# One DMA queue reordered tile by tile in a three-layer interaction network with a top tower

## The chip, the cores and the metric

The kernel runs on one core of one Trainium2 chip. The metric is the device time of one launch in microseconds (us); lower is better. Engines are named as in the profile: PE (TensorE), PEld (its weight loads), DVE (VectorE), ACT (ScalarE), POOL (GpSimd) and SP (SyncE), whose queue issues nearly all transfers. Everything is computed in float32.

## The reference

For 1024 rows, 24 embedding tables of width 16 are looked up. Three interaction layers follow, each an outer product of the embeddings with the last layer's result, contracted with a weight; the sums over the 16 columns, with 16 dense features beside them, go through a three-layer tower.

```python
e = jnp.stack([tbl_0[ids[:, 0]], ..., tbl_23[ids[:, 23]]], axis=1)      # 1024 x 24 x 16
Xk = e
for W in (W0, W1, W2):                                                  # each to 64 channels
    Wr = W.reshape(24, Xk.shape[1], 64)
    Xk = jnp.einsum('bfd,bhd,fho->bod', e, Xk, Wr)
    outs.append(Xk.sum(axis=2))
h = jnp.concatenate(outs + [dense_ctx], axis=1)
h = jnp.maximum(h @ W_top1 + b_top1, 0.0)
h = jnp.maximum(h @ W_top2 + b_top2, 0.0)
y = h @ W_top3
```

## The kernel before

The 1024 rows are cut into 8 tiles of 128 rows and 16 units of 64 rows, so tile t holds units 2t and 2t+1. A unit's data is 64 rows by 16 columns, 1024 elements along the free axis. Four units make a group, for which the tower runs.

POOL gathers a tile's 24 tables one after the other (`gather`, L177) into `x0_rows`, two buffers. After every third gather it runs a memset of 768 columns as a pause (L191), and each gather also waits for a count of DVE products (L194). SP writes the finished tile to DRAM with `store_tile` (L212) and reads it back in three layouts, each of which repeats rows over partitions: `load_a` (three loads of 512 KB, A), `load_c` (two of 512 KB, C; the third third of C is copied on ACT, `copy_c`) and `load_quarters` (96 KB). `wait_stored` (L164) holds SP until a tile's store has landed.

For a unit u the first layer is `cross1(u, i)`: three DVE products Z = A * C (L324), each contracted on PE into the bank `ps_x1`. ACT copies that bank to `x1_sb` (`copy_x1`, L533); this is the unit's x1. The second layer is `cross2(u, n)`, n from 0 to 11: twelve DVE products Z = A * B (L334), each contracted on PE into `ps_x2`. B is x1 repeated over partitions. Its first quarter is made on PE (`make_b(u, 0)`); the other three are loaded by SP from `x1_sb` (`load_b`, L234, six transfers of 256 KB) and copied to PSUM by ACT (`copy_b`, L550). `load_b(u, k)` waits until x1 of the unit has been copied and until ACT has copied quarter k of the unit before. The third layer is `turn_x2`, `turn_x0`, `spread_x0`, `sum_g` and `copy_g`; the tower's matmuls are strewn into the slots by `tower` (L467).

Each engine runs a program of slots, written out by hand: slot u holds the twelve steps of `cross2(u, n)`, and at the step that `x1_at(u)` names (L41) the three of `cross1(u + 1, i)`. Before, that is step 6 in slots 0 and 1 and step 0 in all others. Between the engines stand semaphores alone. Five Z buffers lie between DVE and PE; A has three sets of buffers, C two, B one and x1 two.

SP is one queue, taken in the order of the program: an issue that waits holds all behind it. In its loop (L267 to L293) stand, unit by unit: C(u), A(u), B(u-1), for odd u the store of the next tile, quarters(u). For even u, C(u) waits for the store of its tile.

Of the kernel before, what the change touches and what calls it, by code (L numbers as in the profile page):

```python
# [10 lines left out]
BATCH, F, D, H, DENSE = 1024, 24, 16, 64, 16  # L11
M1, M2 = 512, 256
TILE_ROWS = 128
TILES = BATCH // TILE_ROWS

UNITS = 2 * TILES
W = 4
# [2 lines left out]
COLS = ROWS_U * D  # L20
HALF = COLS // 2
RB = 8
PAUSE = 768
KB = HALF // 128
FR, HR = 8, 16
NI, NJ = F // FR, H // HR
NP2 = NI * NJ
# [6 lines left out]
AS = 3  # L34
WARM = (40, 16, 16, 4)

BURST = 3
PER_SLOT = NI + NP2


def x1_at(u):  # L41

    return NP2 // 2 if u < 2 else 0


def made_x1(u, i):
# [18 lines left out]
def cin_tower(nc, dense_t, ids, tables, w0a, w0b, w1, w2, wt1, bt1, wt2, bt2, wt3, ident, mask, pick, out):  # L65
# [4 lines left out]
    with ctx:  # L70
# [88 lines left out]
        def after(engine, semaphore, count):  # L159

            if count > 0:
                engine.wait_ge(semaphore, count)
# [10 lines left out]
        @block.gpsimd  # L173
        def _(pool):
            pool.wait_ge(ids_in, 16)

            def gather(t, f, landed):  # L177
                pool.indirect_dma_start(  # L178
                    out=x0_rows[t % 2][:, f * D:(f + 1) * D], out_offset=None, in_=tables[f],
                    in_offset=bass.IndirectOffsetOnAxis(ap=ids_sb[:, t * F + f:t * F + f + 1], axis=0),  # L180
                ).then_inc(landed, 16)

            for f in range(F):
                gather(0, f, gathered_part[f // FR])
            pool.wait_ge(part_stored[NI - 1], 16)
            for t in range(1, TILES):
                if t >= 2:
                    wait_stored(pool, t - 2)
                for f in range(F):
                    if f % BURST == 0:  # L190
                        pool.memset(pause_sb[:, :], 0.0).then_inc(paused, 1)  # L191
                        pool.wait_ge(paused, (F * (t - 1) + f) // BURST + 1)

                    after(pool, z_ready, PER_SLOT * (2 * t - 5) + 2 * PER_SLOT * f // F)  # L194
                    gather(t, f, gathered[t % 2])

        @block.sync
        def _(sp):
# [65 lines left out]
            load_quarters(0)  # L264
            load_quarters(1)

            for u in range(2, UNITS):  # L267

                if u == 2:
                    for k in range(NJ - 1):  # L270
                        load_b(u - 1, k)
                    store_tile(1)
                if u % 2 == 0:
                    wait_stored(sp, u // 2)
                sp.wait_ge(z_ready, made_x1(u - 2, NI - 1))
                for i in range(NI - 1):
                    load_c(u, i)
                for i in range(NI):
                    if u >= AS:
                        sp.wait_ge(z_ready, made_x2(u - AS, NP2 - NI + i))  # L280
                    load_a(u, i)
                if u > 2:
                    for k in range(NJ - 1):
                        load_b(u - 1, k)
                if u % 2 == 1 and u + 1 < UNITS:
                    store_tile((u + 1) // 2)
                sp.wait_ge(x0_turned, u - 1)
                load_quarters(u)
                if u == W - 1:
                    for dst, src in ((w2_sb[:, :, :], w2), (wt1a_sb[:, :], wt1[0]), (wt1b_sb[:, :], wt1[1]),  # L290
                                     (wt2_sb[:, :, :], wt2), (wt3_sb[:, :], wt3), (bt1_sb[:, :], bt1),
                                     (bt2_sb[:, :], bt2), (dense_sb[:, :], dense_t)):
                        sp.dma_start(dst, src).then_inc(tower_in, 16)  # L293
            for k in range(NJ - 1):
                load_b(UNITS - 1, k)
            sp.wait_ge(y_ready, GROUPS)
            sp.dma_start(out, y_sb[:, :]).then_inc(y_stored, 16)
            sp.wait_ge(y_stored, 16)
# [1 line left out]
        @block.vector  # L300
        def _(dve):
            dve.wait_ge(mask_in, 16)
            for e in range(2):
                for k in range(2 * KB):
                    nc.vector.tensor_copy(x0_diag[e][:, k, F, :], mask_sb[:, :])
                last = nc.vector.memset(x0_diag[e][:, :, F + 1, :], 0.0)
                nc.vector.memset(x0_quarters[e][QUARTERS * F:128, :], 0.0)
            last.then_inc(diag_fixed, 1)

            dve.wait_ge(w0_in, 32)  # L310
            nc.vector.tensor_tensor(w0s_sb[:, :, :], w0_sb[:, :, :], w0m_sb[:, :, :], ALU.add)\
                .then_inc(w0_ready, 1)

            def cross1(u, i):
                s = made_x1(u, i) - 1
                dve.wait_ge(A_in[u % AS][i], 16 * (u // AS + 1))
                if i < NI - 1:
                    dve.wait_ge(C_in[u % 2][i], 16 * uses(u))
                elif u == 0:
                    dve.wait_ge(c2_in, 32)  # L320
                else:
                    dve.wait_ge(c_copied, 2 * u)
                after(dve, z_used, s - ZR + 1)
                nc.vector.tensor_tensor(Z[s % ZR][:, :], A[u % AS][i][:, :], C[u % 2][i][:, :], ALU.mult).then_inc(z_ready, 1)  # L324

            def cross2(u, n):
                s, j, i = made_x2(u, n) - 1, n // NI, n % NI
                if i == 0:
                    if u == 0 or j == 0:
                        dve.wait_ge(b_made, made_b(u, j))  # L330
                    else:
                        dve.wait_ge(b_copied, (NJ - 1) * (u - 1) + j)
                after(dve, z_used, s - ZR + 1)
                nc.vector.tensor_tensor(Z[s % ZR][:, :], A[u % AS][i][:, :], ps_b[j % 2][:, :], ALU.mult)\  # L334
                    .then_inc(z_ready, 1)

            def sum_x1(u):
                dve.wait_ge(x1_copied, u + 1)
                nc.vector.tensor_reduce(
                    z1_q[:, u * ROWS_Q:(u + 1) * ROWS_Q],  # L340
                    x1_sb[u % 2][:, :].rearrange("p (b d) -> p b d", d=D), AX.X, ALU.add)\
                    .then_inc(z1_ready, 1)

            for i in range(NI):
                cross1(0, i)
            sum_x1(0)
            for u in range(UNITS):
                for n in range(NP2):
                    if n == x1_at(u) and u + 1 < UNITS:
                        for i in range(NI):  # L350
                            cross1(u + 1, i)
                    cross2(u, n)
                    if n == x1_at(u) + 4 and u + 1 < UNITS:
                        sum_x1(u + 1)

        def mm(out, lhsT, rhs, start=True, stop=True):
            return nc.tensor.matmul(out, lhsT, rhs, start=start, stop=stop)  # L357
# [2 lines left out]
        def _(pe):  # L360
# [105 lines left out]

            def tower(g, w, n):  # L467

                if w == 0 and n in (8, 9, 10):
                    at = 4 * (n - 8)  # L470
                    sum_z3(g, range(at, at + F // 6))
                if w == 1 and n in (1, 5, 8):
                    sum_h1(g, (1, 5, 8).index(n))
                if (w, n) == (2, 1):
                    sum_h1(g, 3)
                if (w, n) == (2, 8):
                    sum_h2(g, 0)
                if (w, n) == (3, 1):
                    sum_h2(g, 1)
                if (w, n) == (3, 8):  # L480
                    sum_y(g)

            def slot(u):
                g, w = u // W, u % W
                if u == W:
                    pe.wait_ge(tower_in, 16 * 8)
                for n in range(NP2):
                    if n == x1_at(u) and u + 1 < UNITS:
                        for i in range(NI):
# [9 lines left out]
                        sum_g(u - 1, n // 2 - 1)  # L499
                    if n == 7:  # L500
                        turn_x0(u)
                        if u + 1 < UNITS:
                            make_b(u + 1, 0)
                    if g > 0:
                        tower(g - 1, w, n)

            pe.wait_ge(ident_in, 16)
            pe.wait_ge(part_stored[1], 16)
# [23 lines left out]
        def _(act):  # L532
# [94 lines left out]
            def slot(u):  # L627
# [3 lines left out]
                towers = g > 0  # L631
                if u > 0:
                    copy_x2(u - 1)
                if 2 <= u < UNITS - 1:
                    copy_x1(u + 1)
                if u > 0:
                    copy_x2_rows(u - 1)
                    copy_b(u, 1)
                if towers and w == 1:
# [4 lines left out]
                    relu_h2(g - 1, 1)  # L644
                if u > 0:
                    copy_g(u - 1, 0)
                    copy_b(u, 2)
                    copy_g(u - 1, 1)
                if u == 1:
                    copy_c(2)  # L650
                if u < 2:
                    copy_x1(u + 1)
                elif u + 2 < UNITS:
                    copy_c(u + 2)
                if towers and w == 0:
                    copy_z12(g - 1)
                if towers and w == 1:
                    relu_h1(g - 1, 1)
                spread_x0(u)
# [5 lines left out]
                    relu_h2(g - 1, 0)  # L665
                if towers and w == 3:
                    copy_y(g - 1)
                if u + 1 < UNITS:
                    copy_b(u + 1, 0)
                if u == 1:  # L670
                    copy_c(3)

            act.wait_ge(mask_in, 16)

# [68 lines left out]
```

## Time and profile before

| | us |
|---|---|
| time, median of 3 runs (lowest to highest) | 416.53 (415.58 to 420.79) |
| the profiled execution's own time | 417.1 |
| its span in the trace | 415.3 |
| PE busy | 340.3 |
| DVE busy | 288.1 |
| ACT busy | 188.7 |

The profiled execution has 1.8 us outside the traced span and lies 0.6 us above the median. The trace gives one execution; busy time of PE includes the overlap of pipelined matmuls. The DMA queue of SP moved 71.66 of the 73.61 MB.

### The profile page before, as it was taken

What the parts mean: (1) busy time and instruction counts of PE and PEld (TensorE: products, weight loads), DVE (VectorE), ACT (ScalarE), POOL (GpSimd) and SP (SyncE); (2) the same over time, 40 slices, a digit from 0 to 9 for tenths busy, and PEclk for the clock granted to TensorE, in tenths of its full rate; (3) what the DMA queues carried; (4) which work ended last, traced back from release to release, by engine and by line L of the source; (5) the groups of instructions that cost most, each with busy time, mean ns of one, the idle gap of its engine ahead of it and who ended that gap; (6) DMA issues with size and microseconds to landing.
All of it is one profiled execution on the core that took longest, in us unless ns stands there. A gap on an engine that the chain in (4) does not pass through costs nothing.

```text
span 415.3 us, 5869 instructions
## 1 busy us (share of the span) xinstructions
PE 340.3 (82%) x2184; PEld 146.8 (35%) x2184; DVE 288.1 (69%) x277; ACT 188.7 (45%) x337; POOL 238.0 (57%) x252
## 2 busy tenths in 40 slices
PE   0044899539396899979999999899989989999966
PEld 0043422202041333434444344434342444344353
DVE  2001399229493999787979896989698979897500
ACT  1000025323335474638454746574556386645543
POOL 5775887888888887888788888888800000000000
PEclk9999699958789899969999999999999999999999
DMA  3355946499699997999899979998999699750000
GB/s 102 72 111 113 228 98 158 88 232 243 151 236 230 254 261 151 233 250 252 144 229 243 253 150 239 248 242 159 232 248 240 161 248 247 188 153 2 1 2 0
DMA packets 59262, 73.61 MB, mean 177 GB/s; under 512 B 31489, under 2 KB 36609, under 8 KB 59234
## 3 DMA queue, kind: packets, MB, share of 16 engines
q1 hardware_dynamic: 53090, 71.66, 74.1%
q0 software_dynamic: 6144, 1.59, 3.3%
q8 instruction: 17, 0.28, 0.3%
q14 instruction: 11, 0.09, 0.1%
HBM read 48.05 MB, written 1.58 MB: 119 GB/s over the span
## 4 chain that ended last, share of the span: by engine, by line
PE 34%; DMA 27%; DVE 14%; POOL 12%; issue 7%; ACT 3%; SPq 2%; ACTq 0%; DVEq 0%; POOLq 0%
PE ps_x L357 21%; DMA B_sb<-x_sb 18%; DVE Z L334 12%; POOL x_rows L178 11%; PE ps_tower L357 6%; DMA A<-x_scratch 6%; PE ps_turn L357 3%; DVE Z L324 2%; PE ps_b L357 2%; PE ps_turn L402 2%; POOL pause_sb L191 1%; DMA x_scratch<-x_rows 1%; DMA x_rows<-tbl,ids_sb 1%; SPq L243 1%; ACT x_sb L562 1%
## 5 line engine op out<-in xcount | busy, mean ns | idle before, releaser
L178 POOL DMA_INDIRECT x_rows<-tbl,ids_sb x192 | 195.6, 1019 | 59.2 <-issue 33.8
L334 DVE TENSOR_TENSOR Z<-A,ps_b 128x1024 f32<-128x1024 f32 x192 | 220.7, 1214 | 6.7 <-PE ps_x L357 5.8
L357 PE MATMUL ps_x<-Z,w_sb 128*64 128x512 f32 x768 | 186.1, 604 | 1.3 <-ACT x_sb L562 0.7
L324 DVE TENSOR_TENSOR Z<-A,C 128x1024 f32<-128x1024 f32 x48 | 58.4, 1224 | 89.9 <-DMA A<-x_scratch 39.4
L357 PEld LDWEIGHTS ps_x<-Z,w_sb 128*64 128x64 f32 x768 | 50.0, 138 | 80.9 <-issue 51.2
L357 PE MATMUL ps_x<-Z,w0s_sb 128*64 128x512 f32 x192 | 52.5, 665 | 31.4 <-DVE Z L324 31.3
L557 ACT COPY ps_b<-B_sb 128x1024 f32<-128x1024 f32 x45 | 45.9, 1020 | 34.1 <-DMA B_sb<-x_sb 31.2
L574 ACT ACTIVATE x_diag<-ps_turn,mask_sb 128x192 f32<-128x192 f32 x128 | 50.6, 605 | 10.8 <-PE ps_turn L410 10.7
L191 POOL MEMSET pause_sb<- 128x768 f32 x56 | 42.3, 756 | 3.6 <-DMA x_scratch<-x_rows 3.6
L538 ACT COPY x_sb<-ps_x 128x512 f32<-128x512 f32 x16 | 9.4, 588 | 69.6 <-PE ps_x L357 69.6
L357 PEld LDWEIGHTS ps_x<-Z,w0s_sb 128*64 128x64 f32 x192 | 13.1, 146 | 64.6 <-issue 33.6
L363 PE MATMUL ps_tower<-id_sb 128*128 128x128 f32 x76 | 13.2, 350 | 26.4 <-DMA x_scratch<-x_rows 26.4
L357 PEld LDWEIGHTS ps_turn<-x_diag,x_rows 128*64 128x64 f32 x512 | 26.1, 137 | 18.9 <-issue 17.1
L587 ACT COPY G<-ps_turn 128x416 f32<-128x416 f32 x32 | 16.2, 505 | 35.9 <-PE ps_turn L357 34.9
L547 ACT COPY C<-C 64x1024 f32<-64x1024 f32 x15 | 15.7, 1044 | 36.7 <-DMA C<-x_scratch 32.7
L357 PE MATMUL ps_turn<-x_diag,x_rows 128*64 128x104 f32 x512 | 28.4, 253 | 1.3 <-ACT x_rows L567 0.7
L363 PEld LDWEIGHTS ps_tower<-id_sb 128*128 128x128 f32 x76 | 12.1, 186 | 29.7 <-issue 29.7
L357 PE MATMUL ps_b<-x_sb,pick_sb 64*128 64x512 f32 x76 | 21.2, 638 | 0.2 <-ACT x_sb L538 0.2
L402 PE MATMUL ps_turn<-id_sb,x_sb 128*128 128x128 f32 x64 | 11.4, 305 | 9.8 <-ACT x_sb L562 9.8
L357 PE MATMUL ps_tower<-h,wt_sb 128*64 128x256 f32 (+1 forms) x128 | 17.4, 380 | 1.1 <-ACT h L620 0.6
L402 PEld LDWEIGHTS ps_turn<-id_sb,x_sb 128*128 128x128 f32 x64 | 7.3, 150 | 24.2 <-ACT x_sb L562 17.7
L548 ACT COPY C<-C 64x1024 f32<-64x1024 f32 x15 | 15.7, 1044 | 0.4
(38 smaller groups left out, 135.8 us busy)
## 6 DMA issues: line engine op xcount, KB each, us to landing
A<-x_scratch SPq DMA_DIRECT2D x48, 512.0 KB, 12.6
B_sb<-x_sb SPq DMA_DIRECT2D x90, 256.0 KB, 12.6
C<-x_scratch SPq DMA_DIRECT2D x32, 512.0 KB, 12.5
x_rows<-tbl,ids_sb POOLq DMA_INDIRECT x192, 2.6
x_quarters<-x_scratch SPq DMA_DIRECT2D x16, 96.0 KB
x_scratch<-x_rows SPq DMA_DIRECT2D x7, 192.0 KB, 9.1
w_sb<-w SPq DMA_DIRECT2D x2, 384.0 KB, 4.0
C<-x_scratch SPq DMA_DIRECT2D x2, 256.0 KB
```

What stands on the lines that cost most here:

```text
L178: pool.indirect_dma_start(out=x0_rows[t % 2][:, f * D:(f + 1) * D], out_offset=None, in_=tables[f], in_offset=bass.IndirectOffsetOnAxis(ap ...
L191: pool.memset(pause_sb[:, :], 0.0).then_inc(paused, 1)
L324: nc.vector.tensor_tensor(Z[s % ZR][:, :], A[u % AS][i][:, :], C[u % 2][i][:, :], ALU.mult).then_inc(z_ready, 1)
L334: nc.vector.tensor_tensor(Z[s % ZR][:, :], A[u % AS][i][:, :], ps_b[j % 2][:, :], ALU.mult)\
L357: return nc.tensor.matmul(out, lhsT, rhs, start=start, stop=stop)
L363: nc.tensor.transpose(ps_tower[:, 0:128], id_sb[:, :], id_sb[:, :])
L402: last = nc.tensor.transpose(ps_turn[:, 128 * k:128 * (k + 1)], x2_sb[:, 128 * k:128 * (k + 1)], id_sb[:, :])
L547: nc.scalar.copy(c[NI - 1][0:64, :], c[1][64:128, :]).then_inc(c_copied, 1)
L548: nc.scalar.copy(c[NI - 1][64:128, :], c[0][0:64, :]).then_inc(c_copied, 1)
L557: nc.scalar.copy(ps_b[(k + 1) % 2][:, :], B_sb[k][:, :]).then_inc(b_copied, 1)
L574: last = nc.scalar.activation(x0_diag[u % 2][:, :, 0:F, b].rearrange("p (h k) f -> p k h f", k=2), ps_turn[:, 0:256].rearrange("p (k f h) ...
L587: nc.scalar.copy(G[:, :, at:at + ROWS_Q].rearrange("p j (k b) -> p k j b", b=RB), ps_turn[:, 0:KB * J3 * RB].rearrange("p (k j b) -> p k j ...
```

## The change

SP's loop goes by tiles. For tile t, with u = 2t: store, wait for it, C(u), A(u), C(u+1), quarters(u), B(u), A(u+1), quarters(u+1), B(u+1). B of the odd unit is thus issued ahead of the next tile's store. `x1_at` becomes 6 in even slots and 9 in odd ones (in slot 1 after the last step). POOL's pause stands ahead of every gather and fills 288 columns, and the gathers no longer wait for DVE. PE, DVE and ACT follow: `make_b(u + 1, 0)` of odd slots moves to step 10, `sum_x1(u)` into its own slot, `copy_x1` and `copy_c` to later places in ACT's slot, and some tower pieces to the front of PE's slot. Every instruction and every transfer stays; none is added but POOL's memsets (168 of 288 columns in place of 56 of 768).

```diff
-PAUSE = 768
+PAUSE = 288
...
-BURST = 3
+BURST = 1
...
 def x1_at(u):
-    return NP2 // 2 if u < 2 else 0
+    return NP2 if u == 1 else 9 if u % 2 == 1 else NP2 // 2
...
-                    after(pool, z_ready, PER_SLOT * (2 * t - 5) + 2 * PER_SLOT * f // F)
                     gather(t, f, gathered[t % 2])
...
-            for u in range(2, UNITS):
...
+            load_all_b(1)
+            for t in range(1, TILES):
+                u = 2 * t
+                store_tile(t)
+                wait_stored(sp, t)
+                load_all_c(u)
+                load_all_a(u)
+                load_all_c(u + 1)
+                sp.wait_ge(x0_turned, u - 1)
+                load_quarters(u)
+                load_all_b(u)
+                load_all_a(u + 1)
+                sp.wait_ge(x0_turned, u)
+                load_quarters(u + 1)
+                load_all_b(u + 1)
+                if t == 1:
...
-                    if n == x1_at(u) + 4 and u + 1 < UNITS:
-                        sum_x1(u + 1)
+                    if n == 1 and u > 0:
+                        sum_x1(u)
...
-                        if u + 1 < UNITS:
-                            make_b(u + 1, 0)
+                    if n == (7 if u % 2 == 0 else 10) and u != 1 and u + 1 < UNITS:
+                        make_b(u + 1, 0)
```

`load_all_c`, `load_all_a` and `load_all_b` hold the loops and waits that stood in the old loop. The eight loads of tower weights still stand in the round of tile 1, now behind B(3) and ahead of the store of tile 2.

On SP, around a store in the middle of the run, the names are the buffers: C00 and C01 and A00 to A02 belong to the even unit there, A20 to A22 to the odd unit before it, x1_sb0 and x1_sb1 to an even and an odd unit. Before:

```order
L221 DMA A22<-x0_scratch 128x1x1024
L243 DMA B_sb0<-x1_sb0 128x1x512 x2
L243 DMA B_sb1<-x1_sb0 128x1x512 x2
L243 DMA B_sb2<-x1_sb0 128x1x512 x2
L210 DMA x0_scratch<-x0_rows1 128x24x16
L248 DMA x0_quarters1<-x0_scratch 96x1x256
L226 DMA C00<-x0_scratch 128x1x1024
L226 DMA C01<-x0_scratch 128x1x1024
L221 DMA A00<-x0_scratch 128x1x1024
L221 DMA A01<-x0_scratch 128x1x1024
L221 DMA A02<-x0_scratch 128x1x1024
L243 DMA B_sb0<-x1_sb1 128x1x512 x2
```

And now, from the same load of the odd unit on:

```order
L220 DMA A22<-x0_scratch 128x1x1024
L247 DMA x0_quarters1<-x0_scratch 96x1x256
L242 DMA B_sb0<-x1_sb1 128x1x512 x2
L242 DMA B_sb1<-x1_sb1 128x1x512 x2
L242 DMA B_sb2<-x1_sb1 128x1x512 x2
L209 DMA x0_scratch<-x0_rows1 128x24x16
L225 DMA C00<-x0_scratch 128x1x1024
```

Between the last A load of the odd unit and the first B load made from that unit's x1 stood three B loads of the even unit, the store, a load of quarters, two of C and three of A; now one load of quarters stands there.

On DVE, for one slot in the middle of the run, L324 are the products of the first layer, L334 those of the second and L339 the sum of x1. Before:

```order
L324 TENSOR_TENSOR Z<-A,C 128x1024 x3
L334 TENSOR_TENSOR Z<-A,ps_b 128x1024 x5
L339 TENSOR_REDUCE z_q<-x_sb 128x32
L334 TENSOR_TENSOR Z<-A,ps_b 128x1024 x7
```

Now, from the middle of an even slot to the middle of the next even one:

```order
L330 TENSOR_TENSOR Z<-A,C 128x1024 x3
L340 TENSOR_TENSOR Z<-A,ps_b 128x1024 x8
L345 TENSOR_REDUCE z_q<-x_sb 128x32
L340 TENSOR_TENSOR Z<-A,ps_b 128x1024 x7
L330 TENSOR_TENSOR Z<-A,C 128x1024 x3
L340 TENSOR_TENSOR Z<-A,ps_b 128x1024 x5
L345 TENSOR_REDUCE z_q<-x_sb 128x32
L340 TENSOR_TENSOR Z<-A,ps_b 128x1024 x4
```

The distance from one first layer to the next was twelve second-layer products everywhere; now it is fifteen from an even slot to the odd one and nine from there to the next even one.

## Rows read from the trace of the kernel before

**Rows 1.** Page, part 1: busy us, share of the span, instructions.

```profile
PE 340.3 (82%) x2184; PEld 146.8 (35%) x2184; DVE 288.1 (69%) x277; ACT 188.7 (45%) x337; POOL 238.0 (57%) x252
```

**Rows 2.** Windows: us, busy us per engine, PE clock, DMA share, GB/s.

```profile
core 0: us, PE busy (x) PEld busy (x) DVE busy (x) ACT busy (x) POOL busy (x), PEclk, DMA share, GB/s
65.30:71.60 6.30, 5.61 (x26) 1.55 (x24) 6.30 (x7) 4.77 (x10) 4.84 (x7) 1.00 0.95 250
...
117.00:120.00 3.00, 3.00 (x30) 1.43 (x28) 3.00 (x4) 0.66 (x2) 2.39 (x3) 1.00 1.00 332
178.00:185.00 7.00, 5.56 (x18) 2.40 (x20) 6.14 (x7) 3.35 (x5) 5.51 (x7) 0.51 1.06 251
240.00:244.50 4.50, 4.50 (x32) 1.81 (x30) 4.50 (x6) 2.08 (x3) 3.62 (x5) 1.00 0.41 52
244.50:280.00 35.50, 33.92 (x251) 15.28 (x248) 30.77 (x28) 22.53 (x42) 28.76 (x32) 1.00 1.04 242
280.00:285.00 5.00, 5.00 (x30) 2.05 (x28) 5.00 (x6) 2.47 (x4) 4.12 (x5) 1.00 0.72 78
```

**Rows 3.** Timeline of SP's queue, one tile: start, duration, issue, count.

```profile
232.16 0.36 SPq L210 DMA_DIRECT2D x_scratch<-x_rows  x1
...
242.94 1.19 SPq L226 DMA_DIRECT2D C<-x_scratch  x2
...
262.42 7.17 SPq L243 DMA_DIRECT2D B_sb<-x_sb  x6
269.74 0.49 SPq L210 DMA_DIRECT2D x_scratch<-x_rows  x1
...
283.82 1.19 SPq L226 DMA_DIRECT2D C<-x_scratch  x2
```

**Rows 4.** Timeline of SP's queue, first tiles.

```profile
64.04 4.76 SPq L243 DMA_DIRECT2D B_sb<-x_sb  x6
75.10 0.37 SPq L210 DMA_DIRECT2D x_scratch<-x_rows  x1
78.89 1.19 SPq L226 DMA_DIRECT2D C<-x_scratch  x2
...
97.04 3.78 SPq L243 DMA_DIRECT2D B_sb<-x_sb  x6
```

**Rows 5.** Timeline of DVE: last product of cross1 for units 2, 4 and 14.

```profile
93.22 1.23 DVE L324 TENSOR_TENSOR Z<-A,C 128x1024 f32<-128x1024 f32 x1 [1.29 <-DMA A<-x_scratch]
...
136.22 1.22 DVE L324 TENSOR_TENSOR Z<-A,C 128x1024 f32<-128x1024 f32 x1 [0.99 <-DMA A<-x_scratch]
...
338.86 1.23 DVE L324 TENSOR_TENSOR Z<-A,C 128x1024 f32<-128x1024 f32 x1 [0.70 <-DMA A<-x_scratch]
```

**Rows 6.** Timeline of PE: two full slots' starts, and waits with what follows.

```profile
179.44 1.12 PE L402 MATMUL ps_turn<-id_sb,x_sb 128*128 128x128 f32 x4 [2.36 <-ACT x_sb L562]
180.48 3.68 PE L357 MATMUL ps_x<-Z,w_sb 128*64 128x512 f32 x8
...
261.96 0.66 PE L402 MATMUL ps_turn<-id_sb,x_sb 128*128 128x128 f32 x4 [1.49 <-ACT x_sb L562]
...
278.50 2.75 PE L357 MATMUL ps_x<-Z,w0s_sb 128*64 128x512 f32 x12
...
297.71 1.89 PE L357 MATMUL ps_x<-Z,w0s_sb 128*64 128x512 f32 x8
```

**Rows 7.** Timeline of POOL, gathers of tile 1, and one group of its lines.

```profile
38.89 0.94 POOL L178 DMA_INDIRECT x_rows<-tbl,ids_sb  x1 [0.30 <-issue]
...
41.09 0.75 POOL L191 MEMSET pause_sb<- 128x768 f32 x1
42.11 1.17 POOL L178 DMA_INDIRECT x_rows<-tbl,ids_sb  x1 [0.27 <-POOL pause_sb L191]
...
L733 POOL MEMSET const-float32-1.0<- 128x1 f32 x1 | 0.1, 104 | 0.0
```

**Rows 8.** Groups by line: busy us, mean ns of one, idle before.

```profile
L538 ACT COPY x_sb<-ps_x 128x512 f32<-128x512 f32 x16 | 9.4, 588 | 69.6 <-PE ps_x L357 69.6
```

More of the change, by code:

```diff
@@ L265, in _, with load_all_c @@
             load_quarters(1)
-            for u in range(2, UNITS):
[L269 to L274, printed above, removed]
+            def load_all_c(u):
                 sp.wait_ge(z_ready, made_x1(u - 2, NI - 1))
@@ L277, in _, with load_all_a @@
                     load_c(u, i)
+            def load_all_a(u):
                 for i in range(NI):
@@ L281, in _, with load_all_b @@
                     load_a(u, i)
[L282 to L286, printed above, removed]
+            def load_all_b(u):
+                for k in range(NJ - 1):
+                    load_b(u, k)
+            load_all_b(1)
[6 more added lines that the diff above has]
+                load_all_c(u + 1)
                 sp.wait_ge(x0_turned, u - 1)
                 load_quarters(u)
-                if u == W - 1:
+                load_all_b(u)
[4 more added lines that the diff above has]
+                if t == 1:
                     for dst, src in ((w2_sb[:, :, :], w2), (wt1a_sb[:, :], wt1[0]), (wt1b_sb[:, :], wt1[1]),
@@ L293, in _ @@
                         sp.dma_start(dst, src).then_inc(tower_in, 16)
-            for k in range(NJ - 1):
-                load_b(UNITS - 1, k)
             sp.wait_ge(y_ready, GROUPS)
@@ L347, in _ @@
             for u in range(UNITS):
-                for n in range(NP2):
+                for n in range(NP2 + 1):
                     if n == x1_at(u) and u + 1 < UNITS:
@@ L351, in _ @@
                             cross1(u + 1, i)
-                    cross2(u, n)
-                    if n == x1_at(u) + 4 and u + 1 < UNITS:
-                        sum_x1(u + 1)
+                    if n < NP2:
+                        cross2(u, n)
+                    if n == 1 and u > 0:
+                        sum_x1(u)
         def mm(out, lhsT, rhs, start=True, stop=True):
@@ L467, in tower @@
             def tower(g, w, n):
-                if w == 0 and n in (8, 9, 10):
-                    at = 4 * (n - 8)
+                if w == 0 and n in (6, 8, 9):
+                    at = 4 * (6, 8, 9).index(n)
                     sum_z3(g, range(at, at + F // 6))
-                if w == 1 and n in (1, 5, 8):
-                    sum_h1(g, (1, 5, 8).index(n))
-                if (w, n) == (2, 1):
+                if w == 1 and n in (-1, 5, 8):
+                    sum_h1(g, (-1, 5, 8).index(n))
+                if (w, n) == (2, -1):
                     sum_h1(g, 3)
@@ L477, in tower @@
                     sum_h2(g, 0)
-                if (w, n) == (3, 1):
+                if (w, n) == (3, -1):
                     sum_h2(g, 1)
@@ L486, in slot @@
                     pe.wait_ge(tower_in, 16 * 8)
+                if g > 0:
+                    tower(g - 1, w, -1)
                 for n in range(NP2):
@@ L501, in slot @@
                         turn_x0(u)
-                        if u + 1 < UNITS:
-                            make_b(u + 1, 0)
+                    if n == (7 if u % 2 == 0 else 10) and u != 1 and u + 1 < UNITS:
+                        make_b(u + 1, 0)
                     if g > 0:
                         tower(g - 1, w, n)
+                if u == 1:
+                    for i in range(NI):
+                        cross1(u + 1, i)
+                    make_b(u + 1, 0)
             pe.wait_ge(ident_in, 16)
@@ L633, in slot @@
                     copy_x2(u - 1)
-                if 2 <= u < UNITS - 1:
-                    copy_x1(u + 1)
-                if u > 0:
                     copy_x2_rows(u - 1)
@@ L646, in slot @@
                     copy_g(u - 1, 0)
+                    if u % 2 == 0:
+                        copy_c(u + 1)
                     copy_b(u, 2)
                     copy_g(u - 1, 1)
[L649 to L654, printed above, removed]
+                    if u % 2 == 1 and u + 1 < UNITS:
+                        copy_c(u + 1)
                 if towers and w == 0:
                     copy_z12(g - 1)
+                if u % 2 == 0:
+                    copy_x1(u + 1)
                 if towers and w == 1:
@@ L667, in slot @@
                     copy_y(g - 1)
+                if u % 2 == 1 and u + 1 < UNITS:
+                    copy_x1(u + 1)
                 if u + 1 < UNITS:
                     copy_b(u + 1, 0)
-                if u == 1:
-                    copy_c(3)
             act.wait_ge(mask_in, 16)
```

## The prediction

> **What bounds the kernel now.** I began with busy time. PE is busy 82% of the span, DVE 69% [rows 1], so PE looks like the bound. PE's own floor comes from its timeline: the first-layer matmuls of two neighbouring slots start at 278.50 and 297.71 with no wait in between [rows 6], 19.2 us a slot, 38.4 us a tile. That is what a tile costs when nothing is late.
>
> The next view, SP's queue, gives the real pace of a tile. C of a tile's first unit, right behind a store, is issued at 242.94 and again at 283.82 [rows 3], 40.9 us; over five tiles DVE's last product of cross1 goes from 136.22 to 338.86 [rows 5], 202.6 / 5 = 40.5 us. So a tile takes about 2 us more than PE needs. The reader is to see in the windows what fills it. From 244.50 to 280.00 the DMA share is 1.04 at 242 GB/s; on both sides lie 4.5 and 5.0 us at 52 and 78 GB/s, the store and the wait for it [rows 2]. The queue moves 35.5 us at a flat rate, then stands nearly dry for 4.5 to 5 us, then starts again: 40.0 to 40.5 us. The store issued at 269.74 lets C go only at 283.82, 14.1 us later, since all that was queued ahead of it has to drain first [rows 3]. In steady state the queue is the bound, with PE close behind. A change that moves the same bytes gains at most the dry stretch, and each new dry stretch adds to the tile.
>
> Two things the old order did badly show too: ACT's and PE's waits for B that was queued behind C and A, such as PE's 1.49 us before 261.96 [rows 6], and DVE's waits for A of about 1 us each [rows 5]. They cost nothing beyond the queue's pace.
>
> **The change part by part.** All sums are against the profiled execution, 415.3 us of span plus 1.8 around it, 0.6 above the median.
>
> *Order of the queue.* In a tile x1 must be made twice, and B(u) and B(u+1) wait for it. Before, B(u) was issued with C and A of the next unit queued ahead, so the wait cost no bandwidth. Now B(u) has C(u+1) ahead of it: two of 512 KB, 1.05 MB / 242 GB/s = 4.3 us, against the chain of x1, which is one product of 1.23 [rows 5], a third of 2.75 = 0.9 of matmul [rows 6], 0.59 of copy [rows 8] and some 0.3 of handoffs, 3.0 us, and 1.3 from issue to data (64.04 to 65.30 [rows 2, 4]). 4.3 against 4.3: between 0 and 1 us dry, I take 0.3.
>
> B(u+1) has nothing ahead but 96 KB of quarters, 0.4 us, because the last A(u+1) load, on which x1(u+1) depends, is the last large thing in the queue. Dry time is 3.0 + 1.3 = 4.3 us each tile. From below it is 1.3 (the start of data alone, should the chain shrink to nothing), from above 6.2 (matmul at half clock and a busy ACT); I take 4.3, worked from rows of this very chain. While SP waits there, the odd unit's B, the next store and everything of the next tile stand behind it. DVE can't close the gap: it waits for A(u+1) itself.
>
> The stretch at the store stays: store, wait, C, as before. B ahead of it instead of behind changes who waits, not how long the queue is dry; I count 0.
>
> The step from the old pace: 40.6 + 4.3 + 0.3 = 45.2 us a tile. A second road, link by link, is C issue to last A, 78.89 to 93.22, 14.3; to B issue at 97.04, 3.8 [rows 4, 5]; start of data 1.3; B 6.3 [rows 2]; A(u+1), 1.57 MB at 242, 6.5; chain 3.0; B(u+1) 1.3 + 6.3; store and restart 75.10 to 78.89, 3.8 [rows 4]: 46.6. The two bracket what I use.
>
> *Clock.* From 178.00 to 185.00 the granted clock was 0.51, the 1.2 GHz level; in it lies PE's wait of 2.36 us before 179.44, and eight matmuls behind that took 3.68 us [rows 2, 6]. Before, such waits are seldom. With 45 us of queue against 38.4 of PE, some 7 us a tile PE waits, mostly before cross1 of a tile's first unit, and the chain of x1 that sets the queue's pace then runs its matmul at 1.9 instead of 0.9 us. I add 1.0 per tile, none from below, 4 from above (a whole first layer and half a slot's start at half clock). So 46.2 us a tile, 42 to 50.
>
> The Trainium skill weighs on this (TensorE: Matmul & The Clock Gate, "HAM oscillation — how this bites in real kernels"): a kernel whose compute between transfer waits is short has its clock taken back in every tile, not once. The trace agrees with that after 179.44; by the rule every tile would start slow, and the sum would gain the 4 us above instead of 1.
>
> *Late x1.* `x1_at` of 9 in odd slots puts three products later, where A arrives later anyway; 6 in even slots fits A(u+1). In slot 1 six products move ahead of cross1(2) into DVE's wait for A. All of it is hidden behind the queue, so 0. Without that cover it would be worth the odd wait for A, some 3 us a tile.
>
> *Pauses.* Plain gathers stand 0.94 + 0.30 apart; with a pause 0.94 + 0.75 + 0.27 [rows 7]. A triple is 2 x 1.24 + 1.96 = 4.4, a tile 35.5. A memset of 288 columns lies between 0.10 (one column) and 0.75 (768); on the line through both it is 0.35 [rows 7], the pitch 1.56, a tile 37.4. Tile 1 is on the path: its store is 1.6 to 1.9 us later, I take 1.6 (bounds -4, were it 0.10, and +11, were it 0.75; the nearer row by size decides). Behind each new pause only POOL's own gathers stand. Later tiles have 46 us for 37.4, and without the wait for DVE they start early: 0. ACT, PE and tower moves change no work: 0 while the queue is the bound.
>
> *Sum.* cross1(2) ends its loads at 93.22 + 1.6 = 94.8. The first tile round also holds the tower weights, 1.41 MB at 332 GB/s [rows 2] = 4.3: 46.2 + 4.3 = 50.5. Five more rounds are 231.0. That is cross1(14) at 376.3. Before, 415.3 - 338.86 = 76.4 us [rows 5] followed; nine second-layer products and one sum are now done ahead of it, 9 x 1.14 + 0.6 = 10.9, which leaves 65.5. Span 441.8, plus 1.8: **444 us**.
>
> **The rivals.** *The loads aren't at their limit* (ends faster). If 242 GB/s were no ceiling of the queue but the pace at which SP was let issue, a looser order would move more. For it: the weights went at 332 GB/s [rows 2]. Against it: B alone, with an empty queue, went at 250, and 35 us on end at 242 with share 1.04 has no dips. At 332 the 35.5 us become 25.9, the tile is PE's 38.4, and the sum 94.8 + 42.7 + 192 + 65.5 + 1.8 = 397. The Trainium skill speaks for this rival (DMA: Bandwidth & Descriptors, "Where 436 GB/s comes from"): it gives about 358 GB/s as the limit of a core's loads from DRAM and 435 from SBUF. No row of this case comes near 435, and the loads that repeat rows stay near 242 to 250, so the trace disagrees as far as it goes.
>
> *The dry time is made up* (no change). The gathers' transfers, uneven finishing of the 16 engines and B no longer late could swallow the 4.3 us, so that the tile stays at 40.6 to 41. For it: PE's waits of 1.5 us vanish. Against: they were not the bound. 94.8 + 45.2 + 204 + 65.5 + 1.8 = 411.
>
> *Half clock everywhere* (slower still). PE falls to 1.2 GHz after each tile's wait and then becomes late itself through cross2 of the first slot: 50 us a tile. For it: 178 to 185. Against: PE has 7 us of slack to recover. 94.8 + 54.3 + 250 + 65.5 + 1.8 = 466. It decides once the slow stretch lasts from one cross1 to the next.
>
> **How the numbers follow.** The queue dry once more per tile: 0.77. Its own range, 42.8 to 49 us a tile, is 93.2 + 47.1 + 214 + 65.5 + 1.8 = 422 to 94.8 + 53.3 + 245 + 65.5 + 1.8 = 460. Loads not at their limit 0.06, made up 0.08, half clock everywhere 0.09. I give 423 to 462: above and below it about 0.2 is left out. Measured against 416.5, and with about 2% as what a measurement of this kernel can tell from no change, faster (below 408) has 0.06, within 2% 0.08, slower (above 425) 0.86.
>
> **What would show it.** Right: the windows of the changed kernel have two low stretches per tile, one at the store and a new one of 4 us between the last A landing and B of the odd unit; SP's waits for the copy of x1 grow by some 4 us a tile; DVE's waits at cross1 of odd units are for A; clocks near 0.5 after the longest waits; C issues about 46 us apart; tile 1 stored near 77. Wrong: a single low stretch per tile, or a rate well above 250 GB/s while A and C move, or PE without waits at 38 us a tile.

## The result, and the profile of the changed kernel

The changed kernel takes 463.63 us (median of 10 runs, 459.36 to 466.9) against 417.06 us before (10 runs, 411.8 to 422.9): ratio 1.1148, 95% interval 1.1093 to 1.1204, so 11% slower. The sign was as forecast; 444 was 20 us short, and the range ended at 462. The profiled execution took 460.4 us, with a span of 458.5.

The page's busy line answers to [rows 1]: the work is the same, the span longer.

```profile
PE 357.8 (78%) x2184; PEld 144.5 (32%) x2184; DVE 289.5 (63%) x277; ACT 188.3 (41%) x337; POOL 259.1 (57%) x364
```

SP's queue in one tile of the changed kernel (start, duration, issue, count; compare [rows 3]):

```profile
233.55 1.19 SPq L225 DMA_DIRECT2D C<-x_scratch  x2
234.78 2.14 SPq L220 DMA_DIRECT2D A<-x_scratch  x3
236.97 1.58 SPq L225 DMA_DIRECT2D C<-x_scratch  x2
...
251.24 4.77 SPq L242 DMA_DIRECT2D B_sb<-x_sb  x6
256.05 2.15 SPq L220 DMA_DIRECT2D A<-x_scratch  x3
...
269.59 5.38 SPq L242 DMA_DIRECT2D B_sb<-x_sb  x6
275.01 0.60 SPq L209 DMA_DIRECT2D x_scratch<-x_rows  x1
281.38 1.19 SPq L225 DMA_DIRECT2D C<-x_scratch  x2
```

There are two long gaps in the issues, 239 to 251 and 259 to 270, and each ends with B: SP stands before the wait for x1. From C to C this tile took 47.8 us, where 40.9 stood before [rows 3]. The same tile in windows cut at those places (us, busy us per engine, clock, DMA share, GB/s; compare [rows 2]):

```profile
core 0: us, PE busy (x) PEld busy (x) DVE busy (x) ACT busy (x) POOL busy (x), PEclk, DMA share, GB/s
235.00:250.80 15.80, 11.79 (x78) 4.16 (x76) 8.31 (x8) 7.71 (x15) 13.45 (x17) 1.00 1.03 236
250.80:253.20 2.40, 2.35 (x10) 0.53 (x10) 2.04 (x2) 0.41 (x1) 2.04 (x3) 1.00 0.49 113
253.20:265.20 12.00, 9.63 (x62) 3.81 (x60) 8.70 (x8) 5.07 (x7) 10.10 (x15) 0.86 1.00 255
265.20:271.20 6.00, 6.00 (x48) 2.45 (x43) 5.91 (x6) 3.96 (x8) 4.91 (x9) 1.00 0.14 34
271.20:277.20 6.00, 6.00 (x54) 3.17 (x52) 6.00 (x6) 3.51 (x10) 5.12 (x8) 1.00 1.00 248
277.20:282.90 5.70, 5.70 (x42) 2.44 (x38) 5.46 (x6) 3.59 (x6) 3.46 (x5) 1.00 0.53 53
```

Where the queue moves it moves at the old pace, 236 to 255 GB/s. It is now dry three times a tile instead of once: at B of the even unit (113 GB/s), at B of the odd unit (34) and, as before, at the store (53). Measured by what 242 GB/s would have moved, the three cost 2.4 x (1 - 113/242) = 1.3, 6.0 x (1 - 34/242) = 5.2 and 5.7 x (1 - 53/242) = 4.5 us; before, the one cost 3.4 to 3.5 [rows 2]. The sizes over five tiles stand further down.

SP's waits by cause (us in total, times, longest), the changed kernel first, then the kernel before:

```profile
SPq L242 <- ACT x_sb L552: 181.0, 15, 19.2
SPq L225 <- DMA x_scratch<-x_rows: 38.8, 9, 5.7
```

```profile
SPq L243 <- ACT x_sb L538: 40.0, 9, 19.7
SPq L240 <- ACT ps_b L557: 34.0, 7, 5.4
SPq L243 <- ACT ps_b L557: 28.9, 14, 5.2
SPq L226 <- DMA x_scratch<-x_rows: 15.2, 7, 3.3
```

SP's wait for x1 grew from 40.0 to 181.0 us, 20 us a tile where the prediction said some 4. Its waits for ACT's copies out of the one B buffer (`ps_b`), 34.0 and 28.9 us before, are gone: x1 now comes so late that the B before it has been copied. A long wait of SP alone costs nothing, as what is queued keeps moving; it costs what it lasts longer than the queue has work. The places on DVE that answer to [rows 5], the last product of cross1 for units 2, 4, 6 and 14:

```profile
95.98 1.23 DVE L330 TENSOR_TENSOR Z<-A,C 128x1024 f32<-128x1024 f32 x1 [0.87 <-DMA A<-x_scratch]
...
149.06 1.23 DVE L330 TENSOR_TENSOR Z<-A,C 128x1024 f32<-128x1024 f32 x1 [1.30 <-DMA A<-x_scratch]
...
199.04 1.23 DVE L330 TENSOR_TENSOR Z<-A,C 128x1024 f32<-128x1024 f32 x1 [1.40 <-DMA A<-x_scratch]
...
391.97 1.22 DVE L330 TENSOR_TENSOR Z<-A,C 128x1024 f32<-128x1024 f32 x1 [1.03 <-DMA A<-x_scratch]
```

### The profile page after: what moved, and what is told of

It reads as the page before. It is cut to its first block, busy times and chain, and to the rows that moved or that the text cites. A ratio compares the mean times of both kernels' runs of the same rounds, so it can differ in the third digit from the quotient of the medians.

```text
span 458.5 us, 5938 instructions
## 1 busy us (share of the span) xinstructions
PE 357.8 (78%) x2184; PEld 144.5 (32%) x2184; DVE 289.5 (63%) x277; ACT 188.3 (41%) x337; POOL 259.1 (57%) x364
## 4 chain that ended last, share of the span: by engine, by line
PE 35%; DMA 32%; POOL 12%; DVE 9%; issue 7%; SPq 3%; ACT 1%; DVEq 0%; POOLq 0%; ACTq 0%
DMA A<-x_scratch 25%; PE ps_x L364 22%; POOL x_rows L179 10%; PE ps_tower L364 6%; DVE Z L340 6%; PE ps_b L364 3%; DMA x_scratch<-x_rows 3%; DVE Z L330 2%; POOL pause_sb L192 2%; DMA B_sb<-x_sb 2%; PE ps_turn L364 2%; PE ps_turn L409 2%; DMA x_rows<-tbl,ids_sb 1%; SPq L242 1%; SPq L301 1%
## 5 line engine op out<-in xcount | busy, mean ns | idle before, releaser
L179 POOL DMA_INDIRECT x_rows<-tbl,ids_sb x192 | 199.7, 1040 | 57.4 <-POOL pause_sb L192 46.2
L364 PE MATMUL ps_x<-Z,w_sb 128*64 128x512 f32 x768 | 196.8, 630 | 2.0 <-ACT x_sb L576 0.7
L364 PE MATMUL ps_x<-Z,w0s_sb 128*64 128x512 f32 x192 | 58.0, 705 | 45.2 <-DVE Z L330 44.7
L364 PEld LDWEIGHTS ps_x<-Z,w_sb 128*64 128x64 f32 x768 | 50.5, 143 | 96.1 <-issue 57.8
L192 POOL MEMSET pause_sb<- 128x288 f32 x168 | 59.1, 352 | 5.2 <-DMA x_scratch<-x_rows 5.1
L364 PEld LDWEIGHTS ps_x<-Z,w0s_sb 128*64 128x64 f32 x192 | 12.1, 150 | 81.4 <-DVE Z L330 48.8
L364 PEld LDWEIGHTS ps_turn<-x_diag,x_rows 128*64 128x64 f32 x512 | 26.2, 137 | 19.5 <-issue 17.7
L370 PE MATMUL ps_tower<-id_sb 128*128 128x128 f32 x76 | 11.4, 316 | 26.5 <-DMA x_scratch<-x_rows 26.5
L561 ACT COPY C<-C 64x1024 f32<-64x1024 f32 x15 | 15.6, 1043 | 37.8 <-DMA C<-x_scratch 37.6
L409 PE MATMUL ps_turn<-id_sb,x_sb 128*128 128x128 f32 x64 | 11.9, 314 | 18.7 <-ACT x_sb L576 15.0
L370 PEld LDWEIGHTS ps_tower<-id_sb 128*128 128x128 f32 x76 | 10.5, 166 | 29.7 <-issue 29.7
L581 ACT COPY x_rows<-ps_turn 128x512 f32<-128x512 f32 x16 | 9.4, 585 | 17.6 <-PE ps_turn L409 16.9
```

Of the source, the lines that this page charges most:

```text
L179: pool.indirect_dma_start(out=x0_rows[t % 2][:, f * D:(f + 1) * D], out_offset=None, in_=tables[f], in_offset=bass.IndirectOffsetOnAxis(ap ...
L370: nc.tensor.transpose(ps_tower[:, 0:128], id_sb[:, :], id_sb[:, :])
L409: last = nc.tensor.transpose(ps_turn[:, 128 * k:128 * (k + 1)], x2_sb[:, 128 * k:128 * (k + 1)], id_sb[:, :])
L561: nc.scalar.copy(c[NI - 1][0:64, :], c[1][64:128, :]).then_inc(c_copied, 1)
```

## The experiments

The theory was: the queue is the bound, and it runs dry two more times a tile while SP waits for x1. The rivals were the new order on DVE, PE and ACT by itself, the pauses, and PE's clock. The kernel before ran beside every run; it took 416.64 to 418.33 us. Ratios are to it.

**The queue alone, both ways.** The first run puts SP's old loop back into the changed kernel, the second puts the new loop into the kernel before.

```diff
 # e1_old_queue: the changed kernel
-            for t in range(1, TILES):
...
+            for u in range(2, UNITS):
...
 # e2_new_queue: the kernel before
-            for u in range(2, UNITS):
...
+            for t in range(1, TILES):
...
```

> The changed kernel with SP's old order of issues put back, all else as changed (late x1, single pauses, ACT and PE order). Queue theory (SP's queue runs dry two more times per tile, at B of the even and at B of the odd unit): back to the kernel before, 418 us (408 to 430), C issues of a tile's first unit about 41 us apart. Rival, compute order (the late places of x1 and the order of ACT and PE make the time): stays above 450. Rival, pauses: stays above 450.

> The kernel before with nothing but SP's new order of issues. Queue theory: 460 us (445 to 475), two new stretches per tile in which the transfers stand below 130 GB/s. Rival, compute order: about 417. Rival, pauses: about 417.

Measured: 452.15 us (ratio 1.0874, 1.0765 to 1.0983) and 497.67 us (1.2016, 1.1886 to 1.2146). Both expectations of the queue theory missed. The first run came out as its rivals said (above 450), the second far from theirs (417). The four combinations:

| | old order on the engines | new order on the engines |
|---|---|---|
| old queue | 417 | 452 |
| new queue | 498 | 464 |

So neither part alone makes the loss. The new queue costs 80 us with the old order on the engines and 12 with the new one; the new order on the engines costs 35 us with the old queue and saves 34 with the new one. The right column holds all of it, late x1, the moves on ACT and PE and the new pauses; late x1 by itself was not run. The first run's trace shows why putting the old order of the queue back didn't help. SP's queue there, and the windows:

```profile
224.51 1.18 SPq L225 DMA_DIRECT2D C<-x_scratch  x2
225.73 3.09 SPq L220 DMA_DIRECT2D A<-x_scratch  x3
250.66 4.93 SPq L242 DMA_DIRECT2D B_sb<-x_sb  x6
```

```profile
226.00:238.00 12.00, 7.87 (x38) 3.17 (x36) 5.64 (x6) 3.44 (x5) 9.83 (x16) 0.73 1.07 237
238.00:252.00 14.00, 14.00 (x90) 5.36 (x88) 10.55 (x9) 8.16 (x15) 11.83 (x18) 0.99 0.60 133
```

C and A of the odd unit are queued ahead of B, as before, but x1 of the even unit is now made at step 9 of the slot and not at step 0. SP waits from 228.8 to 250.66, and what was queued is used up first: 14.0 x (1 - 133/242) = 6.3 us are dry. It is the same loss as in the changed kernel, by another cause: the queue is dry whenever x1 comes later than the bytes ahead of its B last. The theory stands, but "the order of the queue" was too narrow a name for it; the place of x1 is the other half.

The second run is 38 us over its expectation by a wait that the theory left out. With x1 early, SP may ask for B before ACT has copied the last B out of the one buffer, and the issue stops between the quarters:

```profile
SPq L240 <- ACT ps_b L564: 75.3, 12, 10.6
SPq L243 <- ACT ps_b L564: 52.2, 26, 3.6
```

```profile
244.12 1.19 SPq L226 DMA_DIRECT2D C<-x_scratch  x2
...
261.67 8.69 SPq L243 DMA_DIRECT2D B_sb<-x_sb  x6
270.41 2.10 SPq L221 DMA_DIRECT2D A<-x_scratch  x3
...
283.69 7.89 SPq L243 DMA_DIRECT2D B_sb<-x_sb  x6
...
298.06 1.19 SPq L226 DMA_DIRECT2D C<-x_scratch  x2
```

The two B issues of this tile last 3.9 and 2.5 us longer than in the changed kernel (8.69 for 4.77, 7.89 for 5.38), and A and the store behind them go out that much later. Together that is 6.4 us; from C to C this tile took 53.9 us against 47.8, 6.1 more.

**The pauses.** The changed kernel with the gathers of before.

```diff
-PAUSE = 288
+PAUSE = 768
...
-BURST = 1
+BURST = 3
...
+                    after(pool, z_ready, PER_SLOT * (2 * t - 5) + 2 * PER_SLOT * f // F)
                     gather(t, f, gathered[t % 2])
```

> The changed kernel with the old gathers: a pause of 768 columns before every third one, and the wait for DVE. Queue theory: 461 us, at most 3 us less than the changed kernel since tile 1 is stored 1 to 3 us earlier (458 to 466). Rival, pauses (single pauses and gathers without the wait slow the loads in every tile): 430 or less.

Measured: 465.91 us (1.1174, 1.1028 to 1.132), the changed kernel's time within the intervals, and as the queue theory expected. The pauses and the gathers' wait play no part in the loss that this run could tell, some 6 us. With the old queue they were not put back.

**The clock.** The changed kernel with transposes on PE ahead of cross1 of the even units.

```diff
+                    if u >= 4 and u % 2 == 0:
+                        for _ in range(16):
+                            nc.tensor.transpose(ps_x1[:, 0:128], id_sb[:, :], id_sb[:, :])
                 pe.wait_ge(z_ready, s + 1)
```

> The changed kernel with 16 transposes on PE ahead of cross1 of every even unit from 4 on (some 2 us of work, in PE's wait, into the bank that cross1 overwrites), so that PE is busy while it waits. Queue theory alone: no gain, 462 to 468 us. Rival, clock (the half clock after that wait costs 1 to 4 us a tile): 445 to 457 us, and the granted clock of the run rises from 0.926 towards 0.96.

Measured: 457.75 us (1.0998, 1.0879 to 1.1117), with a granted clock of 0.941 for the span where the changed kernel has 0.926. The time lies between the two expectations, the interval overlaps that of the changed kernel, and the profiled span is 458.9 against 458.5: inconclusive. The middle of the gain is 6 us; the two intervals allow anything from none to some 14. The traces say more. In the changed kernel the chain from the last product of cross1 to B's issue, for an even unit, in a tile at full clock and in one at the 1.2 GHz level:

```profile
248.22:251.24 3.02, 1.69 (x8) 0.40 (x8) 3.02 (x3) 0.58 (x1) 2.69 (x3) 1.00 1.02 220
296.90:300.81 3.91, 3.49 (x12) 0.74 (x10) 3.91 (x4) 0.58 (x1) 3.37 (x5) 0.50 0.66 137
```

The chain takes 3.0 us at full clock and 3.9 at half. For the even units 4 to 14 it is 3.9 in three of six tiles, those from 149.06, 199.04 and 296.90. With the transposes it is still 3.9 and 3.8 in two of six, so the run changed little of what it was to test.

**Is the queue dry, and how long?** Useless loads were put where it should be dry, into spare buffers: three per tile in the changed kernel, and three in the kernel before, where the queue should be full. `load_spare`, whose body is not printed here, loads 512 KB of the tile's rows.

```diff
 # e6_spare_after
+                load_spare(t, 0)
                 load_all_b(u)
...
+                load_spare(t, 1)
+                load_spare(t, 2)
                 load_all_b(u + 1)
 # e7_spare_before
                     load_a(u, i)
+                if u % 2 == 1:
+                    for i in range(3):
+                        load_spare(u // 2, i)
```

> The changed kernel with three useless loads of 512 KB per tile, one ahead of B of the even unit and two ahead of B of the odd unit, into spare buffers that nothing reads: 1.57 MB, 6.5 us of transfer a tile at 242 GB/s. Queue theory (about 2.4 and 5.5 us dry at those two places): nearly free, 464 to 476 us. Rival, the loads' rate itself bounds the changed kernel: +6.5 us for each of 7 tiles, 505 to 512.

> The kernel before with the same three useless loads per tile, behind A of the odd unit. Queue theory (the queue is full there, so bytes are time): +6.5 us for each of 7 tiles less what PE hides, 455 to 465 us. Rival, PE or the chain of waits bounds the kernel before: 425 or less.

Measured: 469.65 us (1.1311, 1.1219 to 1.1404), 6 us over the changed kernel, and 459.2 us (1.106, 1.0982 to 1.1138), 42.6 us over the kernel before. The pages' packet lines of the first and the second run show the same bytes:

```profile
DMA packets 62287, 84.63 MB, mean 182 GB/s; under 512 B 31825, under 2 KB 36945, under 8 KB 62258
```

```profile
DMA packets 62286, 84.62 MB, mean 185 GB/s; under 512 B 31825, under 2 KB 36945, under 8 KB 62258
```

Both move 11.0 MB more than their base. Before, these cost 42.6 us, which is 258 GB/s: there, bytes are time. In the changed kernel they cost 6. Both expectations of the queue theory were met. This is the cleanest evidence of the study, and it needs no reading of a trace: the kernel before was bound by its queue, and the changed one has gaps in it at these two places that hold the same bytes.

The place at B of the even unit was then sized by itself, with one load and with three:

```diff
 # e8_one_spare_even
+                load_spare(t, 0)
                 load_all_b(u)
 # e9_three_spares_even
+                load_spare(t, 0)
+                load_spare(t, 1)
+                load_spare(t, 2)
                 load_all_b(u)
```

> The changed kernel with one useless load of 512 KB per tile, 2.2 us of transfer, ahead of B of the even unit. If the stretch there is dry for some 2.4 us as the windows of the changed kernel show: free, 462 to 468 us. If it is dry for the 0.3 us that the prediction took: +1.9 us for each of 7 tiles, 474 to 480.

> The same place with three useless loads, 6.5 us of transfer a tile. Dry for 2.4 us: +4.1 us for each of 7 tiles, 488 to 496 us. Dry for 0.3 us: +6.2, 503 to 510. Not bound by the queue at that place: 470 or less.

Measured: 466.23 us (1.1188, 1.1094 to 1.1282), no different from the changed kernel, and 495.0 us (1.1861, 1.1769 to 1.1952), 31.4 us over it, both as expected for a dry stretch of 2.4 us. The second is 4.5 of 6.5 us in each of 7 tiles, which leaves about 2.0 us dry at this place; the windows above gave 1.3 in one tile, and the prediction took 0.3. The 2.0 is a rough size, since the stretch at the odd B of that run is longer too, 7.5 x (1 - 30/242) = 6.6 us for 5.2:

```profile
284.50:292.00 7.50, 7.50 (x62) 3.49 (x60) 6.28 (x6) 5.71 (x10) 0.77 (x1) 1.00 0.14 30
```

**A of the odd unit ahead of B of the even one**, to fill that place with work that is needed:

```diff
-                load_all_b(u)
                 load_all_a(u + 1)
+                load_all_b(u)
```

> The changed kernel with A of the odd unit issued ahead of B of the even one, so that three loads more are queued while x1 of the even unit is made. Queue theory: the dry stretch at B of the even unit goes (2.4 us a tile), but that B lands later and cross1 of the odd unit with it: 445 to 458 us. Rival, clock or compute order: no change, 460 to 467.

Measured: 494.43 us (1.1914, 1.1826 to 1.2002): the expectation missed by far. ACT and SP show what it overlooked:

```profile
264.72 3.80 SPq L242 DMA_DIRECT2D B_sb<-x_sb  x6
268.56 0.80 SPq L247 DMA_DIRECT2D x_quarters<-x_scratch  x1
290.00 4.67 SPq L242 DMA_DIRECT2D B_sb<-x_sb  x6
```

```profile
275.47 1.02 ACT L571 COPY ps_b<-B_sb 128x1024 f32<-128x1024 f32 x1 [10.78 <-DMA B_sb<-x_sb]
```

```profile
248.00:265.00 17.00, 13.42 (x80) 4.72 (x78) 9.89 (x9) 8.12 (x15) 14.33 (x19) 0.90 1.05 237
265.00:290.00 25.00, 16.23 (x90) 6.14 (x88) 14.17 (x14) 9.03 (x14) 18.55 (x27) 0.80 0.57 126
```

The first stretch is full now, 237 GB/s to 265. But B of the even unit lands behind three A loads, ACT waits 10.8 us for it, and cross1 of the odd unit stands on DVE behind the products that need that B. So B of the odd unit is issued 25.3 us after B of the even one, where 18.4 were needed in the changed kernel (251.24 to 269.59), and the queue is dry for longer than was saved: 25.0 x (1 - 126/242) = 12.0 us. The long wait at the second B is again x1, later than the bytes ahead of it last. With the three useless loads at this place B is late as well: DVE waits 5.95 us for it, and 26.0 us pass from B to B.

**A store that the queue doesn't wait for.** From the kernel before, the store of the next tile goes ahead of B of the even unit, so that B's bytes move while the store lands; the gathers lose their wait for DVE.

```diff
 # v1_store_ahead
+                if u % 2 == 1 and u + 1 < UNITS:
+                    store_tile((u + 1) // 2)
                 if u > 2:
                     for k in range(NJ - 1):
                         load_b(u - 1, k)
-                if u % 2 == 1 and u + 1 < UNITS:
-                    store_tile((u + 1) // 2)
 # v2_store_ahead_late: as v1, but for u == 3 the store stays behind B
 # v3_no_pause: as v2, and
-BURST = 3
+BURST = F
```

> The kernel before with a tile's store issued one B load earlier (ahead of B of the even unit, behind A of the odd one), and the gathers without their wait for DVE so that the tile is there by then. Queue theory: B's transfers fill the 4.5 to 5 us in which the queue waits for the store, 2 to 4 us a tile less until PE's 38.4 us bound it: 398 to 412 us. Rival, PE bounds already: 414 to 420.

> The kernel before with the store of tiles 3 to 7 one B load earlier, tile 2's store at its old place, and the gathers without their wait for DVE. Queue theory: 1.5 to 2 us less for each of 5 tiles, without the wait for tile 2's gathers that the version before it had: 403 to 411 us. Rival, PE bounds already: 414 to 420.

> As the run before, and with POOL's pauses cut to one ahead of each tile. Gathers 1.24 us apart, tile 1 stored some 5 us earlier and everything behind it: 398 to 407 us. Rival, the pauses keep the gathers from slowing the loads or POOL itself: no gain over the run before, or more.

Measured: 415.37 us (1.0008, 0.9937 to 1.008), no change; 413.51 us (0.9906, 0.9867 to 0.9944); 402.62 us (0.9652, 0.9577 to 0.9727). The first is a miss, in the range of its rival (PE bounds already), but the trace shows another cause: it waits for the gathers. SP's largest wait there:

```profile
SPq L209 <- DMA x_rows<-tbl,ids_sb: 118.0, 10, 27.0
```

27.0 us once, for tile 2, with B and all the rest behind it. With tile 2's store left at its place 4 us are gained, less than the 7 to 15 that were expected, and with the pauses gone 15, as expected. The third version beats both kernels by 3.5% and more; its windows, one per tile:

```profile
190.00:229.00 39.00, 38.18 (x248) 15.74 (x246) 35.04 (x33) 23.40 (x41) 30.20 (x31) 1.00 1.01 233
229.00:267.00 38.00, 38.00 (x276) 17.16 (x274) 35.22 (x32) 24.63 (x45) 29.62 (x29) 1.00 1.05 240
267.00:304.00 37.00, 37.00 (x244) 15.46 (x242) 33.95 (x32) 22.78 (x39) 1.88 (x2) 1.00 0.99 238
```

A tile takes 37 to 39 us, the queue moves 233 to 240 GB/s on the mean of a tile, and PE is busy for all of the last two tiles, so PE looks like the bound in them, with the queue close behind: in windows of 0.5 us a dry stretch of 1.3 to 2.6 us a tile is left, where the kernel before has 3.5 to 4.0. How the 15 us divide between the start and the tiles was not taken apart.

## Why the prediction was right in kind and short in size

*The bound and the sign.* Right. The queue bounds the kernel before (added bytes cost 42.6 us there), and the new dry stretch at B of the odd unit is there: 4.3 us were taken, 5.2 are in the windows.

*The tile round is the term that was mis-sized.* The sum had 46.2 us a tile; five rounds took 391.97 - 149.06 = 242.9, 48.6 each. By place, the span of 458.5 against the 441.8 of the sum: 1.2 at the start (95.98 against 94.8), 2.6 in the first round (53.1 against 50.5), 5 x 2.4 = 11.9 in the five rounds, 1.0 in the tail (66.5 against 65.5). The remaining 3 us are the profiled execution, which lies that much below the median. The 48.6 lie inside the 42.8 to 49 that the sum allowed; the other terms and those 3 us carried the median past the range.

The dry time of all five rounds, read in windows of 0.5 us against 242 GB/s (us a tile, mean, lowest to highest):

| | before | changed kernel | taken as new |
|---|---|---|---|
| at B of the even unit | none | 1.7 (1.3 to 2.6) | 0.3 |
| at B of the odd unit | none | 5.3 (4.8 to 5.9) | 4.3 |
| at the store | 3.7 (3.5 to 4.0) | 4.0 (3.6 to 4.3) | 0 |

The dry time rose by 7.4 us a tile, the round by 48.6 - 40.5 = 8.1; the other 0.7 was not taken apart.

*The step that failed first:* "4.3 against 4.3: between 0 and 1 us dry, I take 0.3". It is 1.7. The chain itself was right: 3.0 us at full clock, 248.22 to 251.24. Wrong were the bytes set against it. The prediction let all of C(u+1)'s 4.3 us begin when DVE gets the last A load of unit u. But that product starts at 248.22, and the transfers go on at full rate only to 250.8: some 2.6 us were left. The trace of the kernel before shows it already, from the first data of C(2) to the last product of cross1(2):

```profile
80.50:93.22 12.72, 3.21 (x8) 0.62 (x8) 2.49 (x2) 2.08 (x2) 10.38 (x12) 0.58 1.05 238
```

```profile
248.22 1.23 DVE L330 TENSOR_TENSOR Z<-A,C 128x1024 f32<-128x1024 f32 x1 [1.39 <-DMA A<-x_scratch]
```

12.72 us at 238 GB/s are 3.03 MB, and C and A of the unit are 2.62. The other 0.4 MB, 1.7 us of transfer, came from what stood behind them in the queue (a small part are gathers). So when DVE is let go by the last A load, C(u+1) is partly through.

*The odd B* went short by the same step, 5.3 for 4.3. The rate falls before DVE is let go, as nothing large stands behind the last A load, and the prediction began its 4.3 us at the product:

```profile
361.40:362.86 1.46, 1.46 (x16) 0.59 (x12) 0.55 (x1) 1.46 (x2) 0.00 (x0) 1.00 0.58 115
```

```profile
362.86 1.23 DVE L330 TENSOR_TENSOR Z<-A,C 128x1024 f32<-128x1024 f32 x1 [0.91 <-DMA A<-x_scratch]
```

In this tile 1.46 x (1 - 115/242) = 0.8 us are lost ahead of the product; in the three others where DVE waited for that load it is 1.0 to 1.4.

*The second road*, link by link, was nearer, 46.6 against the 47.8 of the tile shown: from C to B of the even unit 18.1 were taken and 17.7 measured, from there to B of the odd unit 17.1 and 18.4, from there to the next C 11.4 and 11.8. Its first link is a measured stretch, so it holds the even B's dry time; the sum that was used went by the first road.

*The clock*, 1.0 a tile, was about twice too large: the chain lost 0.9 us in three of the five rounds, 0.5 a tile, and that is part of the 1.7 above.

*Late x1 at 0* was wrong as an account of the parts, though harmless in the sum: with the new queue the new order on the engines is worth 34 us, with the old one it costs 35. The 34 us are 4.9 a tile, and they are not DVE's wait for A that the prediction named, some 3 us, but, as far as the tile above shows, the wait for the one B buffer, which late x1 avoids.

*Pauses and gathers.* Nearly right: the memset of 288 columns takes 352 ns in the page's groups (0.35 was taken), tile 1 was stored at 78.22, 1.2 to 1.5 us later than the 76.7 to 77 that was said (the start of the sum above), and the gathers of before bring nothing back.

*The rivals.* That loads are not at their limit fell with the 42.6 us; the limit of 358 or 435 GB/s that the Trainium skill gives (DMA: Bandwidth & Descriptors, "Where 436 GB/s comes from") is not reached by these loads, whose added bytes went at 258. That the dry time is made up fell with the result. Half clock everywhere, 466 us, came near the measured time by accident: the tile round of 48.6 comes from the dry queue, and PE was granted full clock in all three dry windows above, and in every tile from the odd unit's last product of cross1 to its B.

## What to carry to other kernels

A queue that is the bound stays full only if the bytes issued ahead of a waiting issue last longer than the chain that ends its wait; the order of the queue and the place of that chain's first step on the engines are one decision, and changing one alone cost 80 us, the other 35. When a load's reader is let go, part of what stands behind that load has already moved: here 0.4 MB of it. To see it, compare the bytes moved with the bytes asked for. To learn whether a queue is full, add bytes that nobody reads: 11 MB cost 43 us where it was full and 6 where it was not.

## What the runs showed that was not expected

The new order on the engines and the new queue cost 35 and 80 us alone and 47 together: each takes away part of the other's loss. And filling the first dry stretch with loads that are needed, the A loads of the next unit, made the kernel 31 us slower, as the useless loads did: what stands in front of a B load mattered in these two runs by how much it delayed that B, not by whether its bytes were useful.
